# Attention written out group by group, with the next group's first product inside this group and the context's rotation inside the first

## The chip, the cores and the metric

The kernel runs on one core of a Trainium2 chip. The metric is device time in microseconds (us). Engines are named as the profile names them: PE is TensorE's matmul stream and PEld its weight loads, DVE is VectorE, ACT is ScalarE, POOL is GpSimd, SP is SyncE, which here only issues DMAs.

## The reference

A gated cross-attention block, then a mixture of experts, both on `x` of 8 batches of 112 tokens, 512 wide. The context has 375 rows of 128 for each batch.

```python
q = (layernorm(x) @ Wq.T)                       # 16 heads of 128
q_big = rope(einsum('bshk,hkq->bshq', q, w_kc_q))   # 384 wide
kv_r = rope(ctx)                                # 128 wide, same for all heads
q_r = q_big @ W_qr;  k_r = kv_r @ W_kr          # 64 wide
attn = softmax(q_r @ k_r.T)
ctx_c = attn @ kv_r
x = x + tanh(g_xattn) * concat_heads(ctx_c @ w_kc_kv.T) @ Wo.T
# experts: layernorm, router, top 4 of 8, three layers 512-1024-1024-512, gated sum
x = x + tanh(g_ffn) * experts(layernorm(x))
```

## The kernel before

**Numbers in three passes.** Most products are made of float32 operands split in a high and a low part of type fp32r, three matmuls for each product: high by high, high by low, low by high (`three_pass`, lines 30 to 34). ACT makes each high part by a copy out of PSUM, and DVE makes the low part by a subtraction. A few products (G, M, the score query, transposes) are plain float32 matmuls, and each of these but the transposes stands in the trace as two records.

**Set-up (lines 199 to 398, 503 to 518).** SP issues, in this order, `x` in four loads, the two gates, the rotation tables, the whole context `kv_raw` in one load whose pieces are rows of 128 numbers, the identity `ident`, then the weights of heads 0 and 1. DVE takes the statistics of `x` for 8 batches of 112 tokens and makes `xn`, PE turns it (it needs `ident`), ACT and DVE split it into `xnT_hi` and `xnT_lo`. DVE rotates three batches of the context and POOL five (`rope_context`, lines 180 to 189), PE turns each (`kvT`), and ACT and DVE split both forms. PE waits for all of it (line 517) before the first head.

**Attention (lines 520 to 662).** All engines run a hardware loop over 4 groups `j` of 4 heads `k`. PE's order in one group is

```python
g_and_m(0); q_head(0)
for k in range(HQ):
    latents(k, 0); latents(k, 1)
    if k + 1 < HQ:
        g_and_m(k + 1); q_head(k + 1)
        score_query(k, 0); score_query(k, 1)
scores(0, 0); scores(0, 1)
score_query(HQ - 1, 0); score_query(HQ - 1, 1)
scores(0, 2); scores(0, 3)
```

`q_head` makes the head's query (24 matmuls of 448 columns for two halves `c` of the tokens), `latents` makes its 384 wide latent (18), and `score_query` multiplies the rotated latent by G = W_qr.T W_kr (6 float32 matmuls). M is the product of w_kc_kv and Wo. Between latents and score query lies the rotation: for each of six tiles ACT copies the two halves crosswise (`turned`), DVE multiplies by the cosine (line 415), POOL multiplies `turned` by the sine (line 250), DVE adds (line 423). At `k` = 3 nothing but two score products stands between them on PE.

Then comes the part over batches: for `b` in 0 to 7 and each of the four heads `hh`, `turn` (three transposes of the probabilities), `scores(b + 1, hh)`, `attend(b - 1, ..)` and `project(b - 2, ..)`. A projection is 3 matmuls of 512 columns for each head and batch, so 12 for a batch, and goes by way of `accumulate` on DVE into `acc`. The context product's split `cx_hi`, `cx_lo` is made by ACT and DVE from `bank_m`. The last projection of the group waits for the last `context_lo`. In `b` = 0 PE has only `turn` and `scores`, in `b` = 1 some of `attend` too.

**Experts (from line 684).** Routing works on tiles of 112 tokens by 8 batches. PE waits for all constants (`iota` is the last), then for each batch turns 4 pieces and makes 8 records of logits; ranks, gates and lists follow, with one one-hot product for each batch (lines 1036, 1176). In the loop over experts, the next expert's list costs 4 matmuls for each batch of tokens (`lists_of`, line 1157).

## Time and profile before

| | |
|---|---|
| median of 3 runs | 1401.34 us (1400.66 to 1403.53) |
| the profiled execution | 1402.2 us |
| its span, first to last instruction | 1400.4 us |
| PE busy | 1289.1 us, 92% |
| DVE, ACT, POOL busy | 715.8, 658.8, 377.4 us |
| first query product of the attention begins | 58.08 us |
| attention's last matmul begins | 603.27 us |
| first expert matmul begins | 659.14 us |

### The profile page before, as it was taken

The page shows a single profiled execution, that of the slowest core. Times are in us where ns is not written, and L with a number is a line of the kernel's source. Part 1 is how long each engine was busy: PE and PEld are TensorE (multiplying, and loading weights), DVE is VectorE, ACT ScalarE, POOL GpSimd, SP SyncE. Part 2 cuts the span into 40 slices and gives each one's busy share as a digit, 9 for nine tenths or more (in the row PEclk, how much of TensorE's full clock was granted, in tenths as well). Part 3 has the DMA queues.
Part 4 walks back from the last instruction along what each step waited for, and adds up shares of the span by engine and source line. Part 5 has one row for each costly group of instructions (what it writes and reads, how often), then busy time and mean ns, then how long its engine had stood idle before and what let it go on. Part 6 is the DMA issues. An engine that isn't in the chain of part 4 may idle for free.

```text
span 1400.4 us, 19429 instructions
## 1 busy us (share of the span) xinstructions
PE 1289.1 (92%) x6084; PEld 1059.1 (76%) x6085; DVE 715.8 (51%) x1276; ACT 658.8 (47%) x1246; POOL 377.4 (27%) x356
## 2 busy tenths in 40 slices
PE   1698999899989998975999999999999999999996
PEld 1475877587668776863877888989889888898885
DVE  3677647665677467645433443434534344343432
ACT  1575556655665566531433444445444434444432
POOL 1564435543553455321011011110111101111011
PEclk9699999999999999965999999999999999999998
DMA  5020012001100100063234244352534423434232
GB/s 171 28 70 10 1 42 65 0 0 54 52 0 0 54 0 0 0 217 109 76 121 109 87 143 99 134 131 94 172 83 135 120 90 122 118 131 131 82 120 45
DMA packets 47226, 112.65 MB, mean 80 GB/s; under 512 B 6063, under 2 KB 15953, under 8 KB 47169
## 3 DMA queue, kind: packets, MB, share of 16 engines
q1 hardware_dynamic: 39681, 94.23, 20.5%
q0 software_dynamic: 7488, 17.83, 6.5%
q14 instruction: 41, 0.34, 0.1%
q8 instruction: 16, 0.26, 0.1%
HBM read 97.88 MB, written 14.16 MB: 80 GB/s over the span
## 4 chain that ended last, share of the span: by engine, by line
PE 54%; DVE 1%; DMA 1%; issue 0%; POOL 0%; SPq 0%; ACT 0%; ACTq 0%; POOLq 0%; DVEq 0%
PE bank_h L32 13%; PE bank_h L33 12%; PE bank_h L34 12%; PE bank_y L32 4%; PE bank_y L34 4%; PE bank_y L33 4%; PE bank_t L1159 2%; PE bank_t L1169 1%; PE bank_t L1130 1%; PE bank_h L1137 0%; DMA iota<-in_iota 0%; DMA xg<-xn_rows,idx_next 0%; PE bank_t L1176 0%; SPq L850 0%; PE bank_y L1169 0%
## 5 line engine op out<-in xcount | busy, mean ns | idle before, releaser
L1103 DVE TENSOR_TENSOR h_lo<-h_full,h_hi 128x512 fp32r<-128x512 f32 x128 | 88.6, 692 | 363.7 <-ACT h_hi L951 363.7
L950 ACT ACTIVATE h_full<-bank_h 128x512 f32<-128x512 f32 x128 | 76.6, 599 | 304.6 <-PE bank_h L34 304.6
L32 PE MATMUL bank_h<-h_hi,w_hi 128*128 128x512 f32 (+1 forms) x512 | 197.2, 385 | 0.0
L33 PE MATMUL bank_h<-h_lo,w_hi 128*128 128x512 f32 (+1 forms) x512 | 194.4, 380 | 0.0
L34 PE MATMUL bank_h<-h_hi,w_lo 128*128 128x512 f32 (+1 forms) x512 | 194.4, 380 | 0.0
L1031 DVE TENSOR_TENSOR w_lo<-raw,w_hi 128x1024 fp32r<-128x1024 f32 x128 | 155.3, 1224 | 31.9 <-ACT w_hi L925 31.9
L925 ACT ACTIVATE w_hi<-raw 128x1024 fp32r<-128x1024 f32 x132 | 138.5, 1064 | 14.0 <-DMA raw<-in_units 14.0
L257 POOL TENSOR_TENSOR probs<-probs,rinv 112x375 f32<-112x375 f32 x128 | 103.7, 813 | 133.6 <-DVE rinv L439 133.6
L250 POOL TENSOR_TENSOR turned<-turned,sin_q 128x448 f32<-128x448 f32 x96 | 120.1, 1269 | 70.3 <-ACT turned L331 70.3
L891 POOL DMA_INDIRECT xg<-xn_rows,idx_next x36 | 37.9, 1054 | 371.4 <-DVE idx_next L1055 363.2
L900 POOL DMA_INDIRECT out_x<-y_sb,idx x32 | 50.5, 1579 | 299.4 <-ACT y_sb L963 294.6
L303 ACT ACTIVATE probs<-bank_b,nmax 112x375 f32<-112x375 f32 x128 | 73.5, 575 | 84.5 <-DVE nmax L433 82.7
L34 PEld LDWEIGHTS bank_h<-h_hi,w_lo 128*128 128x128 f32 x512 | 96.2, 188 | 15.3
L32 PEld LDWEIGHTS bank_h<-h_hi,w_hi 128*128 128x128 f32 x512 | 96.3, 188 | 14.3
L33 PEld LDWEIGHTS bank_h<-h_lo,w_hi 128*128 128x128 f32 x512 | 96.3, 188 | 14.3
L32 PE MATMUL bank_y<-w_hi,h_hi 128*128 128x512 f32 x256 | 103.1, 403 | 3.1 <-DVE w_lo L1031 3.1
L32 PE MATMUL bank_h<-xT_hi,w_hi 128*128 128x512 f32 (+1 forms) x256 | 101.7, 397 | 2.4 <-issue 2.4
L34 PE MATMUL bank_y<-w_hi,h_lo 128*128 128x512 f32 x256 | 101.2, 395 | 0.0
L33 PE MATMUL bank_y<-w_lo,h_hi 128*128 128x512 f32 x256 | 101.0, 394 | 0.0
L33 PE MATMUL bank_h<-xT_lo,w_hi 128*128 128x512 f32 (+1 forms) x256 | 97.9, 382 | 0.0
L34 PE MATMUL bank_h<-xT_hi,w_lo 128*128 128x512 f32 (+1 forms) x256 | 97.8, 382 | 0.0
L575 PE MATMUL bank_g<-roped,g_mat 128*128 128x448 f32 x192 | 82.6, 580 | 7.5 <-DVE roped L423 7.5
(208 smaller groups left out, 2664.1 us busy)
## 6 DMA issues: line engine op xcount, KB each, us to landing
raw<-in_units SPq DMA_DIRECT2D x132, 512.0 KB, 3.5
wq_raw<-in_wq SPq DMA_DIRECT2D x16, 256.0 KB, 2.7
wo<-in_wo SPq DMA_DIRECT2D x16, 256.0 KB, 2.8
wc_raw<-in_wc SPq DMA_DIRECT2D x16, 192.0 KB, 2.7
acc<-in_x SPq DMA_DIRECT2D x4, 448.0 KB, 6.1
out_x<-acc SPq DMA_DIRECT2D x1, 1792.0 KB, 12.7
xn_rows<-xn SPq DMA_DIRECT2D x1, 1792.0 KB, 15.0
wqr<-in_wqr SPq DMA_DIRECT2D x16, 96.0 KB, 2.6
```

What stands on the lines that cost most here:

```text
L32: mm(out, lhs_hi, rhs_hi, start=first, stop=False)
L33: mm(out, lhs_hi, rhs_lo, start=False, stop=False)
L34: return mm(out, lhs_lo, rhs_hi, start=False, stop=last)
L250: pool.tensor_tensor(v, v, sin_q[:, i:i + 1, :].to_broadcast([P, B // 2, S]), ALU.mult).then_inc(sine_ready, 1)
L257: pool.tensor_tensor(probs[:, hh, :], probs[:, hh, :], rinv[:, hh:hh + 1].to_broadcast([S, L]), ALU.mult).then_inc(prob_ready, 1)
L303: nc.scalar.activation(probs[:, hh, :], score_bank(b, hh)[0:S, 0:L], ACT.Exp, bias=nmax[:, hh:hh + 1], accum_out=rowsum[:, hh:hh + 1]).the ...
L575: last = mm(bank_g[1 - c][:, 0:TC], g_mat[:, k % 2, i, :], roped[:, c, i, :], start=(i == 0), stop=(i == QC - 1))
L900: pool.indirect_dma_start(sum_rows, bass.IndirectOffsetOnAxis(ap=idx[:, i:i + 1], axis=0), y_sb[:, i, :], None, compute_op=ALU.add).then_i ...
L925: nc.scalar.activation(w_hi[:, u % RING, :], raw[:, u % RAW, :], ACT.Copy).then_inc(unit_hi, 1)
L950: nc.scalar.activation(h_full[:, m % 2, :], bank_h[m % 3][:, :], ACT.Silu)
L1031: v.tensor_tensor(w_lo[:, u % RING, :], raw[:, u % RAW, :], w_hi[:, u % RING, :].bitcast(F32), ALU.subtract).then_inc(unit_lo, 1)
L1103: v.tensor_tensor(h_lo[m // FK][:, m % FK, 0:CAP], h_full[:, m % 2, 0:CAP], h_hi[m // FK][:, m % FK, 0:CAP].bitcast(F32), ALU.subtract).th ...
```

## The change

- The loop over groups is written out as 16 heads in straight code on every engine.
- Tokens are in 7 tiles of 128 (`NT`) in place of 8 of 112, in `acc`, the layernorms, the projections, the routing and the lists. Rotation, scores and softmax stay by batch.
- ACT issues `ident`, the gates and head 0's query weights on its own queue. SP issues `x`, then tables and the other weights; the context comes late, in two loads, in a layout with long rows. Head 0's query product starts as soon as the first four token tiles are split.
- The context's rotation, turning and splitting move into the first group. POOL multiplies six of its batches behind the sine products of heads 0 to 2, DVE does two whole batches in head 0, between `m_low` and `u_low`, and the additions in heads 1 to 3.
- PE's order is changed: G before and M after the next head's query product, latents of the second half in `bank_g`, so that a query product no longer waits for cosine parts. In a group's last head the first half of the next group's query product stands before the scores, the second half is spread over `b` = 0 and 1, and the next group's latents stand around the last projection. M of the last head moves to `b` = 0.
- The last `accumulate` of a group moves to DVE's order in the next head, behind its cosine products.

```diff
-            with pe.Fori(0, NQ) as j:
...
+            for h in range(H):
+                j, k = divmod(h, HQ)
+                if h and k:
+                    pe.wait_ge(cosine_ready, 2 * QC * h)
+                    pe.wait_ge(w_ready, 2 * h + 2)
+                    if h in (2, 3):
+                        pe.wait_ge(kvT_ready, 2 * h - 2)
+                    latents(h, 0)
+                    latents(h, 1)
+                g_product(h)
+                if h + 1 < H:
+                    pe.wait_ge(w_ready, 2 * h + 3)
+                    if j and k == 0:
+                        pe.wait_ge(acc_ready, NT * j)
+                    q_head(h + 1, 0)
+                    if k < HQ - 1:
+                        q_head(h + 1, 1)
+                if k < HQ - 1:
+                    m_product(h)
+                    if h in (1, 2):
+                        pe.wait_ge(cosine_ready, 2 * QC * h + QC)
+                        turn_context(2 * h - 2)
+                        turn_context(2 * h - 1)
+                    score_query(h, 0)
+                    score_query(h, 1)
+                    continue
+                if j == 0:
+                    turn_context(4)
...
+                scores(j, 0, 2)
...
+                score_query(h, 0)
+                score_query(h, 1)
+                pe.wait_ge(u_ready, 2 * h + 1)
+                scores(j, 0, 3)
                 for b in range(B):
                     for hh in range(HQ):
...
+                        if h + 1 < H:
+                            if b == 0 and hh == 0:
...
+                                m_product(h)
+                            if b < 2 and hh % 2:
+                                q_head(h + 1, 1, range(2 * b + hh // 2, 2 * b + hh // 2 + 1))
...
+                if h + 1 < H:
+                    pe.wait_ge(exp_ready, HQ * B * (j + 1))
+                    pe.wait_ge(w_ready, 2 * h + 4)
+                    latents(h + 1, 0)
                 for hh in range(HQ):
+                    project(j, NT - 1, hh)
+                if h + 1 < H:
+                    pe.wait_ge(pT_ready, HQ * B * (j + 1))
+                    latents(h + 1, 1)
```

DVE's order in a head, new:

```diff
+            for h in range(H):
+                j, k = divmod(h, HQ)
+                for i in range(QC):
+                    cosine_part(h, 0, i)
+                for i in range(QC):
+                    cosine_part(h, 1, i)
+                    add_sine(h, 0, i)
+                if j and k == 0:
+                    accumulate(j - 1, NT - 1)
+                for i in range(QC):
+                    add_sine(h, 1, i)
+                if h + 1 < H:
+                    q_low(h + 1, 0)
+                    if k < HQ - 1:
+                        q_low(h + 1, 1)
+                if k < HQ - 1:
+                    m_low(h)
+                    if h == 0:
+                        dve.wait_ge(table_loaded, 32)
+                        rotate_context(0)
+                        rotate_context(1)
+                    if h in (1, 2):
+                        add_context(2 * h)
+                        add_context(2 * h + 1)
+                        kv_low(2 * h - 2)
+                        kv_low(2 * h - 1)
+                    u_low(h, 0)
+                    u_low(h, 1)
+                    continue
...
+                for hh in range(3):
+                    row_max(j, 0, hh)
...
+                for hh in range(3):
+                    invert_sum(j, 0, hh)
+                u_low(h, 0)
+                u_low(h, 1)
+                row_max(j, 0, 3)
```

The new rotation on DVE, in place (`kvr` holds the loaded context):

```diff
+            def rotate_context(b):
...
+                v.tensor_tensor(kv_rot[:, 0, :, 0:half], kvr[:, at, half:DC], sin_k[:, :, 0:half], ALU.mult).then_inc(rot_dve, 1)
+                v.tensor_tensor(kv_rot[:, 0, :, half:DC], kvr[:, at, 0:half], sin_k[:, :, half:DC], ALU.mult).then_inc(rot_dve, 1)
...
+                v.tensor_tensor(kvr[:, at, :], kvr[:, at, :], cos_k[:], ALU.mult).then_inc(rot_dve, 1)
...
+                v.tensor_tensor(kvr[:, at, :], kvr[:, at, :], kv_rot[:, 0], ALU.add).then_inc(kvr_ready, 1)
```

## Rows read from the trace of the kernel before

**Rows 1.** The page: costly groups, and loads with us to landing.

```profile
L250 POOL TENSOR_TENSOR turned<-turned,sin_q 128x448 f32<-128x448 f32 x96 | 120.1, 1269 | 70.3 <-ACT turned L331 70.3
...
wqr<-in_wqr SPq DMA_DIRECT2D x16, 96.0 KB, 2.6
```

**Rows 2.** Busy time by stretch; then PEclk, DMA share, GB/s.

```profile
29.59:58.08 28.49, 15.22 (x64) 10.65 (x65) 23.12 (x29) 13.91 (x29) 19.68 (x22) 0.64 0.18 53
115.14:126.80 11.66, 9.14 (x25) 4.46 (x25) 9.08 (x17) 5.96 (x13) 7.28 (x7) 0.85 0.01 2
126.80:138.49 11.69, 9.52 (x58) 8.07 (x59) 8.48 (x24) 8.14 (x25) 6.46 (x8) 1.00 0.00 1
138.49:147.59 9.10, 8.43 (x46) 7.00 (x46) 6.21 (x18) 6.13 (x19) 4.34 (x6) 1.00 0.00 0
147.59:155.56 7.97, 7.97 (x47) 7.12 (x46) 5.57 (x15) 4.57 (x13) 3.25 (x5) 1.00 0.01 2
```

**Rows 3.** Timeline of the start: start us, us, engine, what.

```profile
5.43 19.56 SPq L213 DMA_DIRECT2D ident<-in_ident  x1
9.20 2.58 DVE L374 BATCH_NORM_STATS2 stats<-acc 112x6 f32<-112x512 f32 x4 [2.03 <-DMA acc<-in_x]
14.27 3.74 DVE L382 TENSOR_SCALAR xn<-acc,mean_var,rstd 112x512 f32<-112x512 f32 x8
```

**Rows 4.** Timeline of PE, heads 0 and 1.

```profile
58.08 0.74 PE L32 MATMUL bank_q<-xnT_hi,wq_hi 128*128 128x448 f32 x1 [0.62 <-POOL wq_lo L234]
...
61.60 0.41 PE L32 MATMUL bank_q<-xnT_hi,wq_hi 128*128 128x448 f32 x1
...
68.47 0.93 PE L531 MATMUL bank_g<-wkr,wqr 64*128 64x128 f32 x6
69.33 1.12 PE L534 MATMUL bank_m<-wo,wkv 128*128 128x512 f32 x2
70.70 0.47 PE L32 MATMUL bank_q<-xnT_hi,wq_hi 128*128 128x448 f32 x1 [0.24 <-DVE roped L415]
...
75.67 4.67 PE L575 MATMUL bank_g<-roped,g_mat 128*128 128x448 f32 x12
79.83 0.71 PE L32 MATMUL bank_b<-qhk_hi,wc_hi 128*128 128x448 f32 x1
```

**Rows 5.** Timeline of PE: head 3 and the group's end.

```profile
119.90 5.61 PE L575 MATMUL bank_g<-roped,g_mat 128*128 128x448 f32 x10 [0.39 <-DVE roped L423]
...
191.21 0.49 PE L32 MATMUL bank_q<-m_hi,cx_hi 128*112 128x512 f32 x1 [0.60 <-DVE cx_lo L448]
...
194.19 0.93 PE L531 MATMUL bank_g<-wkr,wqr 64*128 64x128 f32 x6
```

**Rows 6.** One microsecond of head 3 by engine, columns as in rows 2.

```profile
121.00:122.00 1.00, 1.00 (x3) 0.52 (x2) 1.00 (x3) 0.19 (x1) 0.00 (x0) 0.50 0.00 0
```

**Rows 7.** Timeline of DVE: the rotation of a head's latents.

```profile
118.30 0.61 DVE L415 TENSOR_TENSOR roped<-bank_q,cos_q 128x448 f32<-128x448 f32 x1
...
119.77 0.61 DVE L415 TENSOR_TENSOR roped<-bank_b,cos_q 128x448 f32<-128x448 f32 x1
```

**Rows 8.** ACT's crosswise copies, grouped: busy us, mean ns, idle.

```profile
L330 ACT ACTIVATE turned<-bank_b 64x448 f32<-64x448 f32 x64 | 34.7, 542 | 3.2 <-PE bank_b L34 0.2
```

**Rows 9.** Timeline of DVE in the set-up, POOL rotating until 46.58.

```profile
44.59 1.14 DVE L185 TENSOR_TENSOR kv_rot<-kv_raw,sin_k 125x192 f32<-125x192 f32 x1
...
46.72 0.55 DVE L187 TENSOR_TENSOR kvr<-kv_raw,cos_k 125x384 f32<-125x384 f32 x1
```

**Rows 10.** Timeline of PE in the routing.

```profile
616.29 0.99 PE L1137 MATMUL bank_h<-ident,xn 112*128 112x112 f32 x4
...
618.45 0.99 PE L1137 MATMUL bank_h<-ident,xn 112*128 112x112 f32 x4
```

**Rows 11.** The chain that ended last, one list step in the experts.

```profile
669.31 0.34 PE bank_t L1159 x4
```

**Rows 12.** The page: the instruction queue.

```profile
q14 instruction: 41, 0.34, 0.1%
```

More of the change, by code:

```diff
@@ L26 @@
 TC = B * S // NC2
+TOK = B * S
+NT = TOK // P
 EPS = 1e-5
@@ new lines, in deviation, with normal, x_high @@
+            def deviation(half):
+                act.wait_ge(mv_ready, half.stop)
+                nc.scalar.activation(rstd[:, half], mean_var[:, half, 1], ACT.Sqrt, bias=eps_col[:]).then_inc(std_ready, 1)
+            def normal(t):
+                act.wait_ge(shift_ready, t // 4 + 1)
+                nc.scalar.activation(xn[:, t, :], acc[:, t, :], ACT.Identity, bias=shift[:, t:t + 1], scale=rstd[:, t:t + 1]).then_inc(xn_act, 1)
+            def x_high(t):
+                act.wait_ge(xT_done, t + 1)
+                nc.scalar.activation(xnT_hi[:, :, t * P:(t + 1) * P], turn_x[t][:, :].rearrange("p (k s) -> p k s", k=DK), ACT.Copy).then_inc(xT_hi_ready, 1)
@@ new lines, in _ @@
+            deviation(slice(0, 4))
+            act.wait_ge(rstd_ready, 1)
+            normal(1)
+            normal(3)
+            w_high(0)
+            x_high(0)
+            x_high(1)
+            deviation(slice(4, NT))
+            x_high(2)
+            x_high(3)
+            act.wait_ge(rstd_ready, 2)
+            normal(5)
+            q_high(0, 0)
+            for t in range(4, NT):
+                x_high(t)
+            q_high(0, 1)
+            w_high(1)
+            act.wait_ge(tanh_ready, 1)
@@ new lines, in _ @@
+            v.memset(eps_col[:], EPS).then_inc(eps_ready, 1)
+            for t in range(4):
+                statistics(t)
+            for t in range(4):
+                aggregate(t)
+            scale(0, slice(0, 4))
+            normal(0)
+            normal(2)
+            for t in range(4, NT):
+                statistics(t)
+            for t in range(4, NT):
+                aggregate(t)
+            x_low(0)
+            x_low(1)
+            x_low(2)
+            scale(1, slice(4, NT))
@@ new lines, in turn_row, with turn_context @@
+            def turn_row(t):
+                wait_xn(pe, t)
+                for k in range(DK):
+                    last = nc.tensor.transpose(turn_x[t][:, k * P:(k + 1) * P], xn[:, t, k * P:(k + 1) * P], ident[:])
+                last.then_inc(xT_done, 1)
+            def turn_context(b):
+                pe.wait_ge(kvr_ready, b + 1)
+                for c in range(LC):
+                    last = nc.tensor.transpose(kv_bank[b][:, c * LP:(c + 1) * LP], kvr[:, LC * b + c, :], ident[0:LP, 0:LP])
+                last.then_inc(kvT_done, 1)
@@ new lines, in g_product @@
+            def g_product(h):
+                s, j = h % 2, h // HQ
+                pe.wait_ge(wgm_loaded[s], 64 * (h // 2 + 1))
+                if h == 0:
+                    pe.wait_ge(xT_ready, 6)
+                elif h % HQ == 0:
+                    pe.wait_ge(cx_ready, B * j)
+                else:
+                    pe.wait_ge(m_ready, h)
+                for c in range(QC):
+                    last = mm(bank_m[:, c * DC:(c + 1) * DC], wqr[:, s, c * P:(c + 1) * P], wkr[:, s, :], start=True, stop=True)
+                last.then_inc(g_done, 1)
@@ new lines, in m_product, with q_head @@
+            def m_product(h):
+                s = h % 2
+                pe.wait_ge(g_ready, h + 1)
+                mm(bank_m[:, :], wkv[:, s, :], wo[:, s, :], start=True, stop=True).then_inc(m_done, 1)
+            def q_head(h, c, parts=range(DK)):
+                s, at = h % 2, slice(c * TC, (c + 1) * TC)
+                for i in parts:
+                    last = three_pass(mm, bank_q[c][:, 0:TC], wq_hi[:, s, i, :], wq_lo[:, s, i, :], xnT_hi[:, i, at], xnT_lo[:, i, at],
+                                      i == 0, i == DK - 1)
+                    if i == DK - 1:
+                        last.then_inc(q_done, 1)
@@ new lines, in latents @@
+            def latents(h, c):
+                pe.wait_ge(q_ready, 2 * h + c + 1)
+                for i in range(QC):
+                    if c and i < 2 and h % HQ:
+                        pe.wait_ge(u_ready, 2 * h - 1 + i)
+                    if c and i == QC - 1:
+                        pe.wait_ge(cosine_ready, 2 * QC * h + 1)
+                    at = slice(i * P, (i + 1) * P)
+                    three_pass(mm, lat_bank[c][i][:, 0:TC], wc_hi[:, h % 2, at], wc_lo[:, h % 2, at],
+                               qhk_hi[:, c, :], qhk_lo[:, c, :], True, True).then_inc(lat_done, 1)
@@ L978, in _ @@
             v.memset(eps_col[:], EPS).then_inc(eps2_ready, 1)
-            for h, half in enumerate((range(0, B // 2), range(B // 2, B))):
+            for h, half in enumerate((range(0, NT // 2), range(NT // 2, NT))):
                 for b in half:
@@ L1064, in _ @@
             dve.wait_ge(rows_stored, 64)
-            for b in range(B):
+            for b in range(NT):
                 hot(0, b)
@@ L1280, in program @@
 def program(nc, io, out):
[L1281 removed]
+    with nc.sbuf_tensor("acc", [P, NT, D], F32) as acc, nc.sbuf_tensor("ident", [P, P], F32) as ident, \
             nc.sbuf_tensor("ffn_gate", [P, 1], F32) as ffn_gate:
```

1027 lines of the change are left out of this document (516 added, 511 removed).

## The prediction, made before the changed kernel was built or run

> **What bounds the kernel now.** I read the busy time by stretch first, then the timelines of the stretches that lose; the page's groups give single durations. Three kinds of loss show. From 29.59 to 58.08 PE is busy for 15.2 of 28.5 us, at a mean clock of 0.64, and before that it does nothing: the set-up is not bound by PE [rows 2]. The timeline of the start says why: the issue of `ident` takes 19.56 us, from 5.43 to 24.99, behind the context's load on SP's queue, while the layernorm's output was ready by 18.0 [rows 3]. The first query product starts at 58.08 and its first nine matmuls run at 0.37 us each, until 61.60, where later ones take 0.20 [rows 4]. The second loss is head 3 of each group: 11.66 us for the stretch from 115.14 [rows 2], with a recorded wait for the rotation ahead of ten of the score query's records, and the clock at 0.50 among them [rows 5, 6]. The third is the first two batches of softmax: 11.69 us for two, where a full batch takes 7.97 with PE busy throughout [rows 2]. The rest is PE's own work, and there only fewer matmuls help.
>
> **Start.** New steps, timed by old rows. `x` has landed by about 11 us as now, since its statistics end at 11.78 [rows 3]; 0.5 MB from ACT's queue go beside it, for which I allow 1 us. With four tiles of seven needed first, statistics, deviation and table load give a first `xn` near 12 us. ACT then makes two `xn`, splits head 0's query weights and copies `xnT_hi` tile by tile; DVE has two `xn`, three more statistics, four `xnT_lo` and the second scale between. Counting each at 0.5 to 0.7 us, the fourth `xnT_lo` is done at 19 us, and that starts `q_head(0, 0)`. Nine to twelve matmuls at half clock and three at full make 4.3 us, the three last turns 1.5, split and latents 3, the second half's query 2.5, its split 1.4, latents 1.8: head 0's latents end at 32.5. Now they end at 68.4 [rows 4], but G and M of head 0 are done by then, 2.0 us. Gain 34 us. Bounds: 40 if the splits hide better, 26 if weights or tiles land 8 us late, about the time that `x` takes now.
>
> **Context in the first group.** PE gets 24 turns; four took 0.99 us in the routing at half clock [rows 10], so 3 us at full. DVE gets two whole rotations in head 0. With POOL busy one half-size multiply took 1.14 us, and the cosine multiply took 0.55 after POOL had stopped [rows 9]. POOL is busy in head 0 (six sine products, two weight splits, then its own rotations), so I take two at 1.14 and two at 0.9 for each batch, 8.1 us. Queued behind them are `u_low(0, ..)`, for which PE waits before the second half's latents of head 1, and head 1's cosines. Counted from the end of head 0's latents, DVE is free of `m_low` at 9.9, rotates until 18.1, and `u_low(0, 1)` ends at 19.3; PE comes to the first of these latents at 13.3 and waits until 18.8. 5.5 us. Alone, at 0.55 a piece, DVE would be done at 14.5: 2 us, the lower bound. In heads 1 and 2 two additions and two `kv_low` on DVE add 2.8 us to about 11 us of work in a head of 15.56; POOL's rotations wait for DVE's additions, so its sine products begin 1.5 to 2 us late, which the query product still covers. In head 3 they are not covered: 2 us from POOL and 2 from DVE's additions and splits, and the softmax batches pay about 1.5 us for eight `kvr_low`. Together 3 + 5.5 + 4 + 1.5 = 14 us lost. Bounds 6 and 24.
>
> The Trainium skill (SBUF — State Buffer, section Who interferes with whom) says that a DVE instruction with two SBUF inputs and a GpSimd instruction that reads SBUF exclude each other for a whole instruction. The rows agree that they slow each other, but by a factor of two. If each of the eight pieces waited out a sine product of 1.27 us [rows 1], DVE would need 14.6 us and the stall would be 12.
>
> **A middle head.** Now 15.56 us, of which 0.24 us, some 0.3 with the late start behind it, is the wait of a query product for cosine parts [rows 4]. It falls, as `bank_q` no longer holds latents. Between latents and score query stand G, the query product and M as before, 6.9 us (68.47 to 75.67 less the wait) [rows 4], so the rotation stays covered. Three in a group: 1.0 us.
>
> **Projections.** 12 matmuls and their wait take from 191.21 to 194.19 [rows 5], so 0.24 us each with the start. One batch fewer for each group: 12 of them, 2.9 us in each of four groups. This is the surest term.
>
> **Head 3.** Let 0 be the end of its latents, 115.0. G and half a query product take 3.3 us, `scores` 0 and 1 one more. The sixth cosine ends at 5.4 (120.38) [rows 7], then `scores` 2, and at 6.0 the score query; by then its additions are far enough, each pair of cosine and addition taking 1.47 us [rows 7]. It ends at 10.5, where it now ends at 10.3 at partly half clock [rows 5]. But DVE now has three maxima and three reciprocals ahead of `u_low`, and ACT three exponentials ahead of `u_high`: `scores` 3 comes at 12.4 to 12.7 and the first turn at 13.2, where it is 11.8 now. 3.3 us of work done for 1.4 later: 1.9 us. Bounds 0 (a new clock drop at the second wait) and 4.
>
> **First batches.** Now the first three take 11.69 + 9.10 us [rows 2], and their PE work, from a full batch of 7.97 less the projections at 2.9 and, for most of two, the context products at 1.8, is 8.5 + 8.0: 4.3 lost, and 1.1 more at the group's end, 0.60 of it recorded before the last projection [rows 5]. New: M (1.2) and four pieces of query product (2.4) fill `b` 0 and 1, but `b` = 2 loses its projection, and each turn still costs what DVE and ACT set now, 11.69 / 8 = 1.46 us (5.8 a batch). I count 2.3 us lost. Gain 3.1 in groups 1 to 3.
>
> **Boundary.** This goes the other way. `q_head(h + 1, 0)` of a group's first head needs `bank_q[0]`, which the last `accumulate` frees, and that stands in DVE's order behind six cosines and three additions of this head. Let 0 be the start of the next group's latents. PE: latents 1.8, last projection to 4.6, latents to 6.5, G to 7.3. ACT's crosswise pairs take 1.1 each with their gap [rows 8]: cosines of the second half cannot start before 6.6, then three pairs of 1.47 [rows 7] to 10.9, `accumulate` to 11.6. PE waits 4.3 us. In head 3 of now waits of less brought the clock to 0.50 [rows 5, 6], and ten records that need 3.5 us by the pace of the twelve in 4.16 [rows 4] took 5.1; so 1.7 more. Three boundaries of 6 us: 18 lost. Bounds 0 (order as I read it, but the first half's work overlaps enough) and 27.
>
> **Group 4.** No next query: 2.9 for projections, 1.0 for cosines, 1.9 in head 3 (G and M stand there as cover), 0.6 lost at `b` = 2. 5.2.
>
> **Routing and lists.** A token tile costs 2.16 us of turns and logits [rows 10]; with smaller DVE operations and one one-hot fewer, 3.4. The loop saves one list step of 0.34 us [rows 11] for each of 8 experts, 2.7. Together 6.1, bounds 5 and 7.
>
> **Straight code.** The instruction queue moved 41 packets, 0.34 MB, in the whole run [rows 12]. Four copies need more, but the first passage through the loop, which is no repetition, shows no wait for issue on PE [rows 4, 5], so I price it at nothing. The other bound is the second rival.
>
> **Sum.** Start 34.0; groups 1 to 3: 3 x (1.0 + 2.9 + 1.9 + 3.1) = 26.7; group 4 5.2; routing and lists 6.1; less 14 and 18. That is 40.0 us. From the profiled execution of 1402.2 (span 1400.4), which stands 0.9 us above the median of 1401.34: 1362.2, against the median 1361.
>
> **Rivals.** (1) No stall at the boundary, because the first additions wait less than I think or something else hides it: 18 us back, 1343. For it: everything else in the change covers waits. Against it: the order on DVE is written. Chance 0.22. (2) It gets slower: instructions come too late. Place: PE's stream, which has no second passage any more. Attention's code taken three more times is, by the packets there are, of the order of 40 to 85 packets more; the nearest row, a small load, took 2.6 us from issue to landing [rows 1]. Sixteen of them unhidden eat the 40; 40 of them give 1361 + 104 = 1465. Against it: the first passage shows none. Chance 0.05. (3) The first group runs worse: POOL and DVE block each other through heads 0 to 3, the loads come late. 10 to 15 us more, 1374. For it: the set-up's DVE pieces doubled beside POOL [rows 9]. Chance 0.22. (4) The forecast, 1352 to 1371: 0.51.
>
> The Trainium skill (TensorE: Matmul & The Clock Gate, Part 4) says that transposes do not count as activity for the clock. In the routing here they run at 0.50 throughout, mixed with logits, which agrees. By that the first query product starts at half clock whatever the turns before it; else 1.7 us are won.
>
> **How the numbers follow.** 1361 is the likeliest. The range of 1343 to 1378 takes in rivals 1 and 3 and leaves out some 2 in 10. What a measurement can tell is about 0.2%, 2.8 us. Faster 0.94, within 0.01, slower 0.05.
>
> **What would show it.** First `wq_hi` matmul near 19 us; a wait of 5 us for `u_low` at head 1's second latents; a wait of 4 us for `acc` before the query product at each group's second head, with the clock at 0.50 behind it; a middle group near 134 us, where (603.27 - 58.08) / 4 = 136.3 is a group now; attention ends near 570. Wrong if the boundary shows no wait for `acc`, if `issue` waits appear on PE, or if the first query product stands behind a DMA.

## The result and the profile after

The changed kernel takes 1385.37 us (median of 4 runs, 1383.28 to 1386.07) where the kernel before took 1402.07 in the same comparison: a ratio of 0.9878, with a 95% interval of 0.9861 to 0.9895. It is faster by 16.7 us where 40 were forecast, and it lies above the forecast range of 1343 to 1378. The profiled execution is the one of 1383.28, with a span of 1381.2 us; before it was 1402.2 and 1400.4 [rows 2 to 5 are of that one]. The accounts below are made between the two spans, 19.2 us. That is 2.5 us more than the medians give, since the profiled execution of the changed kernel is the fastest of its four.

The timeline of PE at the start of the changed kernel, without the rows of L35 and L36 (start us, us, engine, what, idle time before and its releaser):

```profile
18.55 0.68 PE L34 MATMUL bank_q<-xnT_hi,wq_hi 128*128 128x448 f32 x1 [2.94 <-DVE xnT_lo L463]
...
33.43 1.65 PE L663 MATMUL bank_m<-wkr,wqr 64*128 64x128 f32 x6
```

Against [rows 3, 4] the first query product has come from 58.08 to 18.55, and the latents of head 0 end at 33.4 where they ended at 68.4. That is the largest gain, and it came almost to the number. What was lost shows in the list of waits, PE from 30 to 590 us (releaser, us in total, times, longest):

```profile
PE bank_q L34 <- DVE acc L541: 13.3, 3, 4.5
PE bank_q L650 <- DVE kvT_lo L486: 6.0, 1, 6.0
PE bank_g L713 <- DVE pT_lo L530: 6.0, 7, 1.5
PE bank_b L34 <- DVE u_lo L518: 5.3, 2, 2.7
PE bank_g L34 <- DVE u_lo L518: 3.9, 1, 3.9
PE bank_m L669 <- ACT g_mat L337: 3.4, 1, 3.4
```

The busy time by stretch says where the first group spends it. The columns are as in [rows 2]: the stretch and its length, the busy time of PE, PEld, DVE, ACT and POOL with the number of instructions, the granted clock, the DMA share and GB/s. The stretches are head 0, 1, 2, then from the latents of head 3 to the first turn of the probabilities, and the first batches; the last two rows are the first boundary:

```profile
33.40:56.50 23.10, 19.20 (x63) 14.49 (x63) 19.96 (x28) 12.60 (x25) 18.37 (x17) 0.80 0.13 42
56.50:72.10 15.60, 15.60 (x69) 11.80 (x68) 12.17 (x19) 9.15 (x19) 11.11 (x12) 1.00 0.19 59
72.10:89.20 17.10, 15.89 (x70) 11.73 (x69) 14.35 (x21) 11.33 (x23) 15.06 (x15) 1.00 0.18 55
89.20:110.20 21.00, 14.48 (x56) 10.04 (x56) 15.13 (x24) 10.94 (x24) 12.39 (x11) 0.84 0.00 1
110.20:133.10 22.90, 19.21 (x105) 17.21 (x105) 17.15 (x43) 14.96 (x43) 8.94 (x11) 0.93 0.13 41
...
183.20:188.60 5.40, 0.95 (x8) 0.77 (x7) 5.36 (x8) 2.66 (x6) 4.08 (x3) 0.74 0.00 0
188.60:192.60 4.00, 4.00 (x11) 3.58 (x12) 1.45 (x3) 0.00 (x0) 0.00 (x0) 0.50 0.00 0
```

Read the PE column against the first number, and then the clock. Head 0 takes 23.1 us for 19.2 of PE work, partly at half clock; head 3 leaves PE idle for 6.5 of 21. At the boundary PE does nothing from G's end until the `acc` of the last group is there, and the four microseconds behind that run at 0.50. The timelines of PE and of DVE there:

```profile
183.22 0.93 PE L663 MATMUL bank_m<-wkr,wqr 64*128 64x128 f32 x6
188.60 0.71 PE L34 MATMUL bank_q<-xnT_hi,wq_hi 128*128 128x448 f32 x1 [4.45 <-DVE acc L541]
```

```profile
186.84 1.01 DVE L513 TENSOR_TENSOR roped<-roped,turned 128x448 f32<-128x448 f32 x1
...
187.77 0.68 DVE L541 TENSOR_TENSOR acc<-bank_q,acc 128x512 f32<-128x512 f32 x1
```

I count groups from the end of one first head's latents to the next (the first G of the changed kernel, the second of the old one in [rows 4]). Before, the groups took 136.6, 136.3 and 136.5 us; now 149.8, 135.2 and 136.5.

### The profile page after: what moved, and what is told of

Its sections match the earlier page's. It is cut to its first block, busy times and chain, and to the rows that moved or that the text cites. A ratio compares the mean times of both kernels' runs of the same rounds, so it can differ in the third digit from the quotient of the medians.

```text
span 1381.2 us, 17823 instructions
## 1 busy us (share of the span) xinstructions
PE 1278.1 (93%) x5985; PEld 1064.1 (77%) x5986; DVE 715.2 (52%) x1265; ACT 655.0 (47%) x1245; POOL 379.6 (27%) x354
## 4 chain that ended last, share of the span: by engine, by line
PE 54%; DVE 1%; DMA 1%; issue 0%; POOL 0%; SPq 0%; ACT 0%; ACTq 0%; POOLq 0%; DVEq 0%
PE bank_h L34 13%; PE bank_h L36 12%; PE bank_h L35 12%; PE bank_y L34 4%; PE bank_y L35 4%; PE bank_y L36 4%; PE bank_t L1340 1%; PE bank_t L1350 1%; PE bank_t L1311 1%; PE bank_h L1318 0%; DMA iota<-in_iota 0%; DMA xg<-xn_rows,idx_next 0%; PE bank_t L1357 0%; SPq L1031 0%; PE bank_y L1350 0%
## 5 line engine op out<-in xcount | busy, mean ns | idle before, releaser
L36 PE MATMUL bank_h<-h_hi,w_lo 128*128 128x512 f32 (+1 forms) x512 | 195.0, 381 | 0.0
L35 PE MATMUL bank_h<-h_lo,w_hi 128*128 128x512 f32 (+1 forms) x512 | 194.5, 380 | 0.0
L1106 ACT ACTIVATE w_hi<-raw 128x1024 fp32r<-128x1024 f32 x132 | 138.4, 1063 | 13.0 <-DMA raw<-in_units 13.0
L36 PEld LDWEIGHTS bank_h<-h_hi,w_lo 128*128 128x128 f32 x512 | 96.1, 188 | 16.9
L35 PEld LDWEIGHTS bank_h<-h_lo,w_hi 128*128 128x128 f32 x512 | 96.2, 188 | 15.3
L35 PE MATMUL bank_y<-w_lo,h_hi 128*128 128x512 f32 x256 | 101.5, 396 | 0.0
L36 PE MATMUL bank_y<-w_hi,h_lo 128*128 128x512 f32 x256 | 101.4, 396 | 0.0
L35 PE MATMUL bank_h<-xT_lo,w_hi 128*128 128x512 f32 (+1 forms) x256 | 98.0, 383 | 0.0
L36 PE MATMUL bank_h<-xT_hi,w_lo 128*128 128x512 f32 (+1 forms) x256 | 97.9, 382 | 0.0
L513 DVE TENSOR_TENSOR roped<-roped,turned 128x448 f32<-128x448 f32 x96 | 88.7, 960 | 0.0
## 6 DMA issues: line engine op xcount, KB each, us to landing
xn_rows<-xn SPq DMA_DIRECT2D x1, 1792.0 KB, 12.7
```

The costliest lines, as they stand in the source:

```text
L35: mm(out, lhs_hi, rhs_lo, start=False, stop=False)
L36: return mm(out, lhs_lo, rhs_hi, start=False, stop=last)
L513: v.tensor_tensor(roped[:, c, i, :], roped[:, c, i, :], turned[:, c, i, :], ALU.add).then_inc(rope_ready, 1)
L1106: nc.scalar.activation(w_hi[:, u % RING, :], raw[:, u % RAW, :], ACT.Copy).then_inc(unit_hi, 1)
```

## The experiments

**The boundary alone.** The last `accumulate` of a group moves on DVE ahead of the second half's cosine products.

```diff
                 for i in range(QC):
                     cosine_part(h, 0, i)
+                if j and k == 0:
+                    accumulate(j - 1, NT - 1)
                 for i in range(QC):
                     cosine_part(h, 1, i)
                     add_sine(h, 0, i)
-                if j and k == 0:
-                    accumulate(j - 1, NT - 1)
```

> The changed kernel with the last accumulate of a group placed on DVE ahead of the second half's cosine products, right behind the first half's three. My theory of the boundary: the wait for acc (4.45 us at 188.60, 13.3 us in the three boundaries) and the half clock behind it (some 1.7 us each) come from DVE's order alone, so all of it goes, 18 us, and the time is about 1367. Rival: DVE cannot run it earlier without making the cosine products and additions late by 0.7 us each, and the wait only moves to the score query, which then waits for roped; the gain is then 5 us or less, 1380. In the trace the first theory shows no wait for acc and about 15.1 us from G of a group's first head to G of its second (21.3 now).

1365.61 us, ratio 0.9736 [0.9717, 0.9754]. The timelines of DVE and of PE:

```profile
180.92 0.63 DVE L505 TENSOR_TENSOR roped<-bank_b,cos_q 128x448 f32<-128x448 f32 x1 [0.51 <-ACT turned L331]
181.55 0.69 DVE L541 TENSOR_TENSOR acc<-bank_q,acc 128x512 f32<-128x512 f32 x1
183.30 0.62 DVE L505 TENSOR_TENSOR roped<-bank_g,cos_q 128x448 f32<-128x448 f32 x1 [1.06 <-ACT turned L331]
```

```profile
183.27 0.93 PE L663 MATMUL bank_m<-wkr,wqr 64*128 64x128 f32 x6
184.13 0.47 PE L34 MATMUL bank_q<-xnT_hi,wq_hi 128*128 128x448 f32 x1
```

The addition fits into a time in which DVE waited for ACT anyway, so it costs nothing there. The wait for `acc` is gone, head to head takes 15.0 us where it took 21.3, and the last matmul of attention starts at 565.96 for 586.28. So the boundary cost 20.3 us by the traces, 19.8 by the medians, and the order on DVE was all of its cause.

**GpSimd's weight split in a group's last head.** In the changed kernel `low_part(h + 2)` stands behind the sine products of every head; here the last head's goes behind the softmax.

```diff
                 sine(h)
-                if h + 2 < H:
+                if h + 2 < H and k < HQ - 1:
                     low_part(h + 2)
...
+                    if h + 2 < H:
+                        low_part(h + 2)
```

> The changed kernel with GpSimd's subtraction for the weights of head h + 2, in the last head of a group, moved from behind the sine products to behind the softmax. Theory: in head 3 these two GpSimd instructions (1.64 and 1.38 us from 96.27) run beside DVE's last additions (1.36 us each, 5.46 for four from 94.27, where some took 0.62 to 0.67 with GpSimd idle) and so make u_lo late, for which PE waits 2.65 us in each middle group. Without them the four additions take some 3.3 us, the wait falls to 1 us or less, and the four groups gain 5 to 7 us: 1378. Rival: the additions are slowed by the sine products themselves, or the wait belongs to the exponentials on ACT that stand ahead of u_hi; then the gain is under 2 us.

1381.2 us, ratio 0.9853 [0.9836, 0.9869], against 0.9878. The end of attention comes 6.3 us earlier by the trace, and the three groups take 148.6, 133.7 and 133.4. Head 3 of the second group in the changed kernel, first DVE, then GpSimd:

```profile
239.80 4.50 DVE L513 TENSOR_TENSOR roped<-roped,turned 128x448 f32<-128x448 f32 x4
...
247.56 1.16 DVE L518 TENSOR_TENSOR u_lo<-bank_g,u_hi 128x448 fp32r<-128x448 f32 x2 [0.27 <-ACT u_hi L345]
```

```profile
240.29 1.66 POOL L235 TENSOR_TENSOR wq_lo<-wq_raw,wq_hi 128x512 fp32r<-128x512 f32 x1
241.91 1.37 POOL L237 TENSOR_TENSOR wc_lo<-wc_raw,wc_hi 128x384 fp32r<-128x384 f32 x1
```

and the same four additions, and the matmul behind `u_lo`, in the experiment (DVE, then PE):

```profile
239.02 2.63 DVE L515 TENSOR_TENSOR roped<-roped,turned 128x448 f32<-128x448 f32 x4
```

```profile
245.60 0.42 PE L34 MATMUL bank_b<-kvT_hi,u_hi 128*112 128x376 f32 x1 [1.16 <-DVE u_lo L520]
```

Two GpSimd instructions make four DVE additions 1.9 us longer, and PE's wait falls from 2.65 us to 1.16. In the third group of the changed kernel the same wait also brought the clock to 0.73 from 384 to 390; the experiment's stretch behind it stays at 1.00. So the mechanism is the one I wrote down, but by the medians the gain is 4.2 us, below the 5 to 7 expected, and the two intervals overlap. Of the 6.3 us won in attention the profile shows 2.6 lost again in the first item of the experts (101.85 us for 99.28), whose code is the same.

**No rotation of the context.**

```diff
-                    rotate_context(KV_DVE + 2 * k)
-                    rotate_context(KV_DVE + 2 * k + 1)
...
-                        rotate_context(0)
-                        rotate_context(1)
...
-                        add_context(2 * h)
-                        add_context(2 * h + 1)
```

(and the two additions of the last head; the waits for `kvr_ready` on PE and ACT become waits for the load.)

> The changed kernel without the rotation of the context: the two rotations on DVE, the six on GpSimd and DVE's six additions are left out, the context is used as it was loaded, and the turns, splits and waits for the load stay. It measures what the rotation costs in the first group. The first group stands at 149.8 us where a middle one takes 135.2. Theory: nearly all of that difference is the rotation and its queueing (the wait of 3.90 us for u_lo in head 1 with the clock down behind it, the wait of 6.04 us for kvT_lo in head 3 with the clock down behind it), so 11 to 13 us go, about 1373. Rival: the turns, the kvT and kvr splits on ACT and DVE and the half clock at the start cost as much as the rotation; then 5 us go, 1380.

The total, 1535.24 us, is of no use: another context gives other attention, another routing and two more items for the experts. Attention alone can be read. It ends 12.6 us earlier (573.73). The same stretches as above for heads 0 and 3:

```profile
32.60:47.70 15.10, 15.10 (x64) 11.14 (x63) 13.46 (x18) 10.81 (x22) 11.44 (x10) 1.00 0.22 70
...
79.00:97.90 18.90, 14.10 (x55) 9.84 (x55) 13.41 (x23) 10.92 (x24) 11.12 (x10) 0.82 0.00 0
```

Head 0 gives back 8.0 us, head 2 1.5, head 3 with its softmax 2.0. But the first group still takes 138.4 us, where a middle one without the boundary takes 128.8: most of what is left, 8.2 us, lies in head 3 and the softmax (92.0 for 83.8), and a wait of 4.3 us (6.0 with the rotation) for `kvT_lo` ahead of the turns of batch 6 is still there. So the rotation was 11.4 us of an excess of 21.0 in the first group. That is the size I expected for the rotation, but not "nearly all" of what the first group costs: 9.6 us stay with the turns, the splits and their order, which this run does not separate.

**The kernel before, with `ident` and head 0's weights loaded first.**

```diff
+            sp.dma_start(ident[:], io["ident"]).then_inc(ident_loaded, 16)
+            load_head(0, 0)
...
-            sp.dma_start(ident[:], io["ident"]).then_inc(ident_loaded, 16)
-            load_head(0, 0)
```

> The kernel before with the loads of ident and of head 0's weights issued right behind x, ahead of the gates, the tables and the context; nothing else is changed. Theory A, that ident's place in the queue is what held the set-up: PE's first turn moves from 29.59 to about 18.5 and the first query product from 58.08 by as much, a gain of 10 us, 1391. Theory B, that the order of PE's work holds it, since the query product stands behind the turns of the rotated context: the turns of x move to 18.5, but the context lands no earlier than now, and the first query product stays near 58, a change of less than 2 us, 1401. By B the 33 us at the start are worth what the move of the context behind head 0 makes of them, and the place of the load alone nothing.

1401.19 us, ratio 0.9996 [0.9987, 1.0006]: no change. PE's timeline:

```profile
16.60 2.47 PE L509 MATMUL bank_b<-ident,xn 112*128 112x112 f32 x12 [16.60 <-DVE xn L382]
...
36.75 0.89 PE L515 MATMUL bank_b<-ident,kvr 125*128 125x125 f32 x3 [12.33 <-POOL kvr L189]
...
57.24 0.74 PE L32 MATMUL bank_q<-xnT_hi,wq_hi 128*128 128x448 f32 x1 [0.62 <-POOL wq_lo L234]
```

The turns start 13 us earlier, and then PE waits 12.3 us for the rotated context. The first query product hardly moves: theory B. The long issue of `ident` in [rows 3], with which the prediction explained the set-up, did not hold the first query product as long as the context stood ahead of it. What the change wins at the start needs the context taken out from there. No run takes the context out and leaves `ident` where it was, so what its place is worth then is open.

**Both edits.**

> The edits of the two kernels before it that keep the whole computation together: the last accumulate early on DVE, and GpSimd's subtractions of a group's last head behind the softmax. If the two stalls are separate, their gains add: 19.8 us and 4.2 us by the medians, 1361. If the boundary's edit had taken some of what the other wins, or the other way round, it stands at 1364 or more. In the trace a middle group should take 126.5 to 127.5 us from the end of latents to the end of latents (135.2 in the changed kernel, 128.8 with the one edit alone, 133.7 with the other).

1359.92 us, ratio 0.9688 [0.967, 0.9706]. Middle groups take 126.9 us; the gains add. In this execution PE waits 7.3 us for `u_lo` in the first group, and not 3.9, with head 0 at 24.1 us for 23.1. In the changed kernel the first matmuls of head 0 ran at half clock (0.37 us from start to start up to 38.9), here at full clock, and in both `u_lo` comes near 53 us: much the same loss is either waited for or spent at half clock.

**The turns of batches 6 and 7 behind the score query**, on top of both.

```diff
-                if j == 0:
-                    pe.wait_ge(kvT_ready, 5)
-                    turn_context(6)
-                    pe.wait_ge(kvT_ready, 6)
-                    turn_context(7)
                 score_query(h, 0)
                 score_query(h, 1)
+                if j == 0:
+                    pe.wait_ge(kvT_ready, 5)
+                    turn_context(6)
+                    pe.wait_ge(kvT_ready, 6)
+                    turn_context(7)
```

(`kv_high` and `kv_low` of 6 and 7 stand behind the splits of `u`.)

> The kernel with both edits, and the turns of batches 6 and 7 of the context on PE moved from ahead of the score query of the first group's last head to behind it, with their splits on ACT and DVE behind those of u. Theory: the wait of 5.9 us for kvT_lo in head 3 is one of order. The turn of batch 6 needs the bank of batch 4, whose split stands on DVE behind four additions of the rotation and two of the context; the score query needs nothing of that, and it runs in the half clock behind the wait. Behind the score query the split has long been done, and the first group gains 4 to 6 us, 1356. Rival: the score query itself is then late, because its own operands come from the same DVE additions, and the wait moves to it or to u_lo and the first turn; then the gain is under 1.5 us, 1360.

1357.35 us, 2.6 less, with intervals that overlap; the traces are the better evidence. Head 3 with its softmax falls from 93.0 to 89.5 us. The wait for `kvT_lo`, 4.2 us in the kernel with both edits, has gone, and 2.8 us of it come back one step later (PE's timeline):

```profile
97.14 4.67 PE L698 MATMUL bank_g<-roped,g_mat 128*128 128x448 f32 x12
...
105.28 0.42 PE L34 MATMUL bank_b<-kvT_hi,u_hi 128*112 128x376 f32 x1 [2.81 <-DVE u_lo L520]
```

Neither theory has it whole: the order was worth some 3.5 us, and part of the wait only moved to `u_lo`, as the rival said.

**`u_low` ahead of the second rotation**, on top of both. It made the kernel slower.

```diff
                         rotate_context(0)
-                        rotate_context(1)
...
                     u_low(h, 0)
                     u_low(h, 1)
+                    if h == 0:
+                        rotate_context(1)
```

> The kernel with both edits, and DVE's second context rotation in head 0 moved behind u_low of that head. Theory: PE's wait of 3.9 us for u_lo and the half clock behind it are paid for DVE's order; with u_low ahead of the second rotation the wait is gone and the first group gains 4 to 5 us, 1357. Rival: the cosine products of head 1 start no earlier than now, as the rotation stands ahead of them all the same, and PE only waits later, at the score query of head 1 for roped; then the gain is under 1.5 us, 1360.

1364.08 us, 4.2 more. The timelines of DVE, GpSimd and PE:

```profile
50.09 1.33 DVE L474 TENSOR_TENSOR kv_rot<-kvr,sin_k 125x192 f32<-125x192 f32 x1
51.34 1.28 DVE L475 TENSOR_TENSOR kv_rot<-kvr,sin_k 125x192 f32<-125x192 f32 x1
52.66 1.37 DVE L477 TENSOR_TENSOR kvr<-kvr,cos_k 125x384 f32<-125x384 f32 x1
54.06 1.37 DVE L479 TENSOR_TENSOR kvr<-kvr,kv_rot 125x384 f32<-125x384 f32 x1
```

```profile
48.65 6.37 POOL L244 TENSOR_TENSOR turned<-turned,sin_q 128x448 f32<-128x448 f32 x5
```

```profile
49.78 0.44 PE L34 MATMUL bank_g<-qhk_hi,wc_hi 128*128 128x448 f32 x1 [2.91 <-DVE u_lo L520]
56.02 0.74 PE L34 MATMUL bank_b<-qhk_hi,wc_hi 128*128 128x448 f32 x1 [4.67 <-DVE roped L507]
```

The wait for `u_lo` fell to 2.9 us, and PE then waits 4.67 us for the first cosine products, ahead of the last latent of head 1, whose bank those products free. The rival named the mechanism, a wait at a later place (it had it at the score query), but the wait is dearer than it thought. The rotation now runs against GpSimd's sine products, and its pieces take 1.28 to 1.37 us each, the small ones as long as the large ones.

**The experts' operands at their old addresses**, on top of both: two unused tiles, no other edit.

```diff
+        spare = sb("spare", [P, 512])
         raw = sb("raw", [P, RAW, UNIT])
...
+        spare2 = sb("spare2", [P, 80])
         onehot = sb("onehot", [P, HOT, CAP], F32R)
```

> The kernel with both edits, and two unused tiles in SBUF (2048 and 320 bytes a partition) that put the weights and activations of the experts at the addresses that they had in the kernel before; no instruction differs. In the changed kernel an item of 448 columns takes 86.46 us, before some 85.85, though it has one list step of 0.34 us less; one of 512 columns takes 94.5 for 95.1. Theory A: the pace of the matmuls hangs on where the operands lie; the items of 448 columns go back to 85.5 and the kernel gains 3 us over the one with both edits. Theory B: it hangs on the stream of instructions, and the items stay at 86.46.

1356.28 us, 3.6 less. The four periods of items with 448 columns, from an item's first matmul to the next item's, are 85.11, 84.97, 85.20 and 85.35 us, where the changed kernel has 86.44 to 86.49; items of 512 columns stay at 94.5 to 94.7. That is theory A.

**All that gained, together.**

> The three edits that gained (the last accumulate early, GpSimd's subtractions late, the turns of batches 6 and 7 behind the score query) and the two unused tiles of the addresses. Each has been seen alone or on top of two others: 1359.9 with two, 2.6 less with the turns, 3.6 less with the addresses. If they add, 1353.7; if the turns' gain was only the spread of the runs, 1356.

1351.62 us (5 runs), ratio 0.9635 [0.962, 0.9651]: 2 us better than the sum, which lies just outside the spread of these runs (1348.51 to 1353.5): the gains add, within the noise.

**One rotation early**, on top of all.

```diff
+            dve.wait_ge(table_loaded, 32)
+            rotate_context(0)
             q_low(0, 1)
...
-                        dve.wait_ge(table_loaded, 32)
-                        rotate_context(0)
                         rotate_context(1)
```

> The same with DVE's first context rotation taken out of head 0 and put ahead of the second split of head 0's query (near 25.8 us, where DVE sits idle for 3.5 us). Theory: head 0 then has one rotation less ahead of u_low, so PE's wait there (7.3 us in the kernel with two edits) falls to 3 or 4, if the context and its tables have landed by 25.8; the time is 1350. Rival: they have not, since the context's second half was issued behind nine other loads; then the split of the query waits behind the rotation on DVE and the start loses what head 0 gains, 1354 or more.

1348.79 us, ratio 0.9611 [0.9594, 0.9628], which overlaps the interval of the kernel before it. Head 0 falls from 24.1 us to 19.4 and the wait for `u_lo` from 7.3 to 2.9; the context had landed. DVE's timeline, GpSimd being idle from 16.0 to 29.8:

```profile
25.66 0.35 DVE L474 TENSOR_TENSOR kv_rot<-kvr,sin_k 125x192 f32<-125x192 f32 x1
25.92 0.35 DVE L475 TENSOR_TENSOR kv_rot<-kvr,sin_k 125x192 f32<-125x192 f32 x1
26.31 0.56 DVE L477 TENSOR_TENSOR kvr<-kvr,cos_k 125x384 f32<-125x384 f32 x1
26.90 0.56 DVE L479 TENSOR_TENSOR kvr<-kvr,kv_rot 125x384 f32<-125x384 f32 x1
```

A whole rotation takes 1.8 us here and 5.3 in the rows of the experiment that made the kernel slower.

**The smaller tile alone**, on top of both first edits (`spare2` without `spare`).

> The kernel with the two edits and only the smaller unused tile (320 bytes a partition, ahead of the one-hot tiles): activations of the experts at the addresses of the kernel before less 2048, weights where the changed kernel has them. Theory: 2048 bytes change nothing and what counts is where the activations lie within a smaller step, so items of 448 columns take 85.1 us, as with both tiles, and 1356.5. Rival: the weights' place, or the 2048 bytes, matters; the items stay near 86.46 and the time at 1359.9.

1355.44 us, ratio 0.9667 [0.9651, 0.9684]; the items take 84.97 to 85.34 us. The 320 bytes do all of it. Groups of PE with the mean ns of one, in the changed kernel (from 900 to 985 us) and then here (from 850 to 935 us):

```profile
L34 PE MATMUL bank_h<-h_hi,w_hi 128*128 128x448 f32 x64 | 23.8, 372 | 0.0
```

```profile
L34 PE MATMUL bank_h<-h_hi,w_hi 128*128 128x448 f32 x64 | 23.5, 367 | 0.0
```

An item has 288 matmuls of 448 columns (96 and 192 in these groups); 4 to 5 ns of each make 1.2 to 1.4 us, where the periods differ by 1.1 to 1.5.

**Both rotations early.**

```diff
             rotate_context(0)
+            rotate_context(1)
             q_low(0, 1)
...
-                    if h == 0:
-                        rotate_context(1)
```

> The kernel with the first rotation early, and the second put right behind it, so that none is left in head 0. With GpSimd idle one rotation takes 1.8 us on DVE (0.35, 0.35, 0.56, 0.56), and there are 3.5 us from 25.7 until the query's split is due. Theory: the last wait of 2.9 us for u_lo and the clock behind it go, head 0 falls from 19.4 to some 16 us, and the time from 1348.8 to about 1346. Rival: the second rotation ends after 29.2 and makes the split late by more than a microsecond, or GpSimd, whose own rotations in head 0 stay, still slows DVE's additions so that u_lo stays late; then 1348 or more.

1346.0 us (5 runs), ratio 0.9601 [0.9587, 0.9614], the fastest version; its interval overlaps that of one rotation early. Head 0 takes 15.0 us and has no wait left, but heads 1 and 2 grow from 15.9 and 17.1 us to 18.5 and 19.8. The waits of PE from 30 to 92 us:

```profile
PE bank_b L34 <- DVE kvT_lo L488: 5.0, 2, 2.7
PE bank_g L34 <- DVE qhk_lo L503: 1.5, 1, 1.5
```

By the traces attention ends at 552.38 us for 552.64: the loss moved on, and what the medians show beyond that is not explained by it.

## Why the prediction was wrong

The parts that carried the forecast came as written: the start was won, and the boundary lost what it was said to lose. What failed is the size of three other terms: the context in the first group (21.0 us lost for 14), groups 1 to 3 (21.2 us won for 26.7) and routing and lists (2.2 us won for 6.1). The terms of the prediction's sum against the traces, with the boundary taken out by the first experiment and the context by comparing the first group with a middle one:

| term | forecast us | measured us |
|---|---|---|
| start | 34.0 | 33.0 (68.47 less 33.43, less 2.0) |
| groups 1 to 3, without context and boundary | 26.7 | 21.2 (to 128.8, 128.8, 130.5 from 136.6, 136.3, 136.5) |
| group 4, without boundary | 5.2 | 4.1 (125.5 and the 2.0 from the start, less 123.4) |
| context in the first group | -14 | -21.0 (149.8 less 128.8) |
| boundary | -18 | -20.3 |
| routing and lists | 6.1 | 2.2 |
| sum | 40.0 | 19.2 |

**Boundary: right.** The wait, its place (`acc` on DVE behind the additions), its length (4.45 for 4.3) and the half clock behind it came as written; it cost 20.3 us for 18, and rival (1) did not happen.

**Start: the number right, the reason half wrong.** 18.55 us for 19, and 33.4 for 32.5. The first nine query matmuls ran at half clock, as written. But the prediction gave the place of `ident` as why the set-up is late, and the fourth experiment shows that this place alone is worth nothing.

**Context in the first group: mis-sized, 7 us.** It was the nearest of the steps to rival (3), whose 1374 is still 11 us below the result. The third experiment and the list of waits say where the 7 us lie. Head 0 lost 8.0 us where the step had a stall of 5.5. The pieces themselves were priced well, all eight at 8.1 us, and they took 7.7; the timelines of DVE and GpSimd there:

```profile
44.12 0.75 DVE L496 SCALAR_TENSOR_TENSOR m_lo<-bank_m,tanh_gate,m_hi 128x512 fp32r<-128x512 f32 x1 [0.88 <-ACT m_hi L341]
44.79 0.83 DVE L472 TENSOR_TENSOR kv_rot<-kvr,sin_k 125x192 f32<-125x192 f32 x1
...
51.08 1.37 DVE L477 TENSOR_TENSOR kvr<-kvr,kv_rot 125x384 f32<-125x384 f32 x1
```

```profile
50.59 3.95 POOL L244 TENSOR_TENSOR turned<-turned,sin_q 128x448 f32<-128x448 f32 x3
```

What failed is what stands around them: DVE was free of `m_low` 1.5 us later than the step had it (44.9, where 9.9 behind the end of the latents is 43.3), and the half clock behind the wait, eight matmuls at 0.37 us for 0.20, was not priced. Head 2 lost 1.5 us that the step held to be covered. The other 3 us are in head 3 and the softmax. There the step did not list the wait ahead of the turn of batch 6, which stands on PE in front of the score query and needs `kvT_lo` of batch 4 from the end of DVE's queue: 6.0 us in the list of waits, and moving the turns gave back about 3.5. Of the whole 21.0 us, the rotation is 11.4 and that order about 3.5; the remaining 6, where the splits of the context run among the first batches of the softmax, were not separated.

The Trainium skill (SBUF — State Buffer, section Who interferes with whom) says that the two kinds of instruction exclude each other; the prediction set that aside for a factor of two. Here the runs agree with the page: a piece that takes 0.35 us alone takes 1.28 to 1.33 beside the sine products, that is, as long as one of those instructions (6.37 us for five), whatever its own size; and a sine product that takes 1.15 us with no such DVE instruction beside it takes 1.41 on average with one (changed kernel, 43 and 53 of the 96). The factor of two was a misreading of [rows 9]: it set a half-size piece beside GpSimd (1.14) against a full-size one alone (0.55), where a half-size piece alone takes 0.35. The sum came out all the same, because [rows 9] were taken beside GpSimd's rotation pieces, and in head 0 most of DVE's pieces stood beside those too; only the last stood beside sine products (from 50.59). The 12 us that the prediction worked out for eight pieces beside sine products describe a case that did not occur.

**Groups 1 to 3: one move not priced, 5.5 us.** The step "Head 3" kept the pairs of cosine and addition at 1.47 us and put `scores` 3 at 12.4 to 12.7 us behind the end of the head's latents; it came at 13.6 in the second group (234.63 to 248.24). In the kernel before, GpSimd has no weights to split in a group's last head; in the new one it has, right beside the last four additions. The second experiment takes that away: `scores` 3 comes at 11.7 (233.86 to 245.60), and the end of attention 6.3 us earlier. The change moves it there in plain sight, and the prediction priced neither it nor the queue it sits in.

**Group 4: 1.1 us.** The step named G and M as the cover for the rotation. M itself waits 3.4 us for `g_mat`, which ACT copies behind its crosswise copies.

**Routing and lists: 3.9 us short.** The step priced a tile of 128 tokens like one of 112. PE's timeline:

```profile
599.42 1.09 PE L1318 MATMUL bank_h<-ident,xn 128*128 128x128 f32 x4
...
601.87 1.09 PE L1318 MATMUL bank_h<-ident,xn 128*128 128x128 f32 x4
```

A tile's step takes 2.45 us for 2.16 [rows 10], so seven cost as much as eight, and only 2.0 us were won in the routing. The list step was saved (28 matmuls of it in a stretch of 85 us that had 32), but the experts take 741.1 us as before (741.2, both in profiles whose first item is a fast one): the smaller tables of the seven chunks shifted what lies behind them in SBUF by 320 bytes, and items of 448 columns became slower by more than the step. The two experiments with unused tiles show that; why that address is slower was not found.

**Straight code: right, as far as the waits tell.** The list of waits has 0.3 us of `issue` in attention, so rival (2) did not happen. No run has the straight code alone.

So no single step carried the error: context, groups 1 to 3, and routing and lists were off by 7.0, 5.5 and 3.9 us, with 2.3 at the boundary and 2.1 at the start and in group 4, all to the same side. The upper end of the range, 1378, is some 4 us above rival (3) and leaves no room for several such misses at once. The version that undoes most of them, and the boundary with them, takes 1346.0 us, 39 less than the changed kernel.

## What to carry to other kernels

When work is moved under another phase, write out the queue of every engine there for the whole stretch, and ask for each wait of the bottleneck engine what stands ahead of the instruction that releases it; the stalls here shrank when one or two instructions moved a few places in a queue, and the move that put a rotation ahead of another releasing instruction (the cosine products of head 1) made the kernel slower. A VectorE instruction with two inputs in SBUF was cheap here with GpSimd idle (0.35 us) and took about as long as one GpSimd instruction beside its products (1.28 to 1.37), so move the one into the other's gaps. If a stretch of plain matmuls changes pace though its code did not, shifting the operands with an unused tile is a cheap test.

## What the runs showed of the hardware

- The pace of matmuls with 448 moving columns depends on where the operands lie in SBUF: 86.4 to 86.5 us an item became 85.0 to 85.3 with 320 bytes of unused space ahead of the activations and nothing else changed. A further 2048 bytes ahead of all weights and activations made no difference.
- Of the 96 additions of 128x448 on DVE in the changed kernel (L513), 64 ran mostly beside GpSimd and took 1.13 us on average, up to 1.69; the 32 others took 0.61.
- The same wait of 2.65 us in front of `scores` 3 left the clock at full in the second group and brought it to half in the third.
- The first item of the experts takes 99.2 to 99.3 us in two profiles and 101.6 to 102.4 in the others, in kernels whose code for it is the same; comparisons of single profiles carry that much.
